# Loops of sixteen tiles, the root moved by one gather, and loads in another order in a graph layer with routed experts

## What was changed

Four things are changed. (1) `Tile.UNROLL` goes from 8 to 16 and `run_steps` writes out 16 steps ahead as before: the loop's body is now 16 steps, it runs twice (steps 16 to 47), and there is one jump back for each stage, ahead of step 32. (2) On POOL the root of tile i-3 stands behind the second gather of tile i instead of the third. (3) At the start SP waits for the stores at once, issues adjacency tiles 1 and 2 and only then the weights; the pairing of the bias moves into step 0 on ACT (behind the sign of tile 1) and on DVE (behind the find of tile 0), and PE waits for weights in step 1 only. (4) w1 and w3 of experts 0 and 1 are loaded in step 64, when all signs are done, with the two blocks of zeros behind them; ACT rounds and DVE splits them ahead of the experts instead of within experts 0 and 1.

```diff
@@ run_steps
-    for j in range(2 * u):
+    for j in range(u):
         step(Tile(0, j), lambda lag, j=j: 0 <= j - lag)
-    with eng.Fori(2, tiles // u - 1) as g:
+    with eng.Fori(1, tiles // u - 1) as g:
...
-        Tile.UNROLL = 8
+        Tile.UNROLL = 16
@@ SP, behind the stores of the layer norm
+            for s in range(LN_OUT):
+                sp.wait_ge(ln_stored[s], 16 * (CHUNKS // LN_OUT))
+            adj_load(Tile(0, 1))
...
+            xn_load(Tile(0, 0))
+            adj_load(Tile(0, 2))
             for dst, src in ((w_line_sb, w_line_t), (w_nb_sb, w_nb_t), (gate_sb, gate_t),
                              (ws1_sb, ws1), (ws3_sb, ws3), (ws2_sb, ws2)):
...
-            sp.dma_start(rows_d[T:T + C, :].rearrange("(p q) n -> p (q n)", p=P), zeros[:, :])\
-              .then_inc(spare_out, 16)
-            sp.dma_start(out[T:T + C, :].rearrange("(p q) n -> p (q n)", p=P), zeros[:, 0:CQ * D])\
-              .then_inc(spare_out, 16)
-            for s in range(LN_OUT):
-                sp.wait_ge(ln_stored[s], 16 * (CHUNKS // LN_OUT))
-            adj_load(Tile(0, 1))
...
             def step(i, valid):
                 if valid(-3):
                     adj_load(i.back(-3))
+                if valid(1) and not valid(0):
+                    sp.wait_ge(sign_done, NT)
+                    for e in range(2):
+                        for part, src in enumerate((w1, w3)):
+                            sp.dma_start(w13_sb[e][:, part, :, :], src[e:e + 1, :, :].rearrange("e (k p) n -> p (e k) n", p=P))\
+                              .then_inc(w13_in[e], 16)
+                    sp.dma_start(rows_d[T:T + C, :].rearrange("(p q) n -> p (q n)", p=P), zeros[:, :])\
+                      .then_inc(spare_out, 16)
+                    sp.dma_start(out[T:T + C, :].rearrange("(p q) n -> p (q n)", p=P), zeros[:, 0:CQ * D])\
+                      .then_inc(spare_out, 16)
@@ POOL, step
-                        if k == 2 and valid(3):
+                        if k == 1 and valid(3):
                             second_root(i.back(3))
@@ ACT, ahead of the steps, and step
-            act.wait_ge(weights_in, 16 * 12)
-            act.activation(bias_high[:, :], bias_sb[:, :], ACT.Copy).then_inc(bias_paired, 1)
-            act.activation(ones_pair[:, :], ones_two[:, :], ACT.Copy).then_inc(bias_paired, 1)
...
                 if valid(-1):
                     sign(i.back(-1))
+                if not i.at_least(1):
+                    act.wait_ge(weights_in, 16 * 12)
+                    act.activation(bias_high[:, :], bias_sb[:, :], ACT.Copy).then_inc(bias_paired, 1)
+                    act.activation(ones_pair[:, :], ones_two[:, :], ACT.Copy).then_inc(bias_paired, 1)
@@ ACT, between tiles and experts
+            for e in range(2):
+                for part in range(2):
+                    round_w13(Tile(0, e), part)
@@ DVE, step (the three operations stood ahead of the steps)
                 elif valid(0):
                     flag_full(i)
+                if valid(0) and not i.at_least(1):
+                    dve.wait_ge(bias_paired, 2)
...
@@ DVE, between tiles and experts, and expert
             compare_ranks(Tile(0, 1))
             make_ids(Tile(0, 1))
+            split_w13(Tile(0, 0))
+            split_w13(Tile(0, 1))
...
-                    for part in range(2):
-                        dve.wait_ge(w13_rounded, 2 * i.n + part + 1)
-                        low_part(w13_low[s][:, part, :, :], w13_high[s][:, part, :, :], w13_sb[s][:, part, :, :])\
-                            .then_inc(w13_split, 1)
+                    if i.at_least(2):
+                        split_w13(i)
@@ PE (these two waits stood ahead of the steps)
                     s4 = t.slot(4)
+                    if not t.at_least(1):
+                        pe.wait_ge(weights_in, 16 * 12)
+                        pe.wait_ge(bias_paired, 5)
```

More of the change, by code:

```diff
@@ L426, in _ @@
             adj_load(Tile(0, 2))
+            for dst, src in ((w_line_sb, w_line_t), (w_nb_sb, w_nb_t), (gate_sb, gate_t),
+                             (ws1_sb, ws1), (ws3_sb, ws3), (ws2_sb, ws2)):
+                sp.dma_start(dst[:, :, :], src.rearrange("(k p) n -> p k n", p=P)).then_inc(weights_in, 16)
+            for r in range(2):
+                for part, src in enumerate((b_line, b_nb, gate_b)):
+                    sp.dma_start(bias_sb[r:r + 1, part * D:min((part + 1) * D, 2 * D + E)],
+                                 src.rearrange("(a n) -> a n", a=1)).then_inc(weights_in, 16)
             def step(i, valid):
@@ L478, in expert @@
                     load_ranks(i.back(-2))
+                s = i.slot(2)
                 if i.at_least(2):
                     sp.wait_ge(w13_split, 2 * (i.n - 1))
[L481 to L484, removed]
+                    for part, src in enumerate((w1, w3)):
+                        sp.dma_start(w13_sb[s][:, part, :, :], src[bass.ds(i.n, 1), :, :].rearrange("e (k p) n -> p (e k) n", p=P))\
+                          .then_inc(w13_in[s], 16)
                 if i.at_least(2):
@@ L731, in _, with round_w13 @@
                .then_inc(totals_out, 16)
+            def round_w13(t, part):
+                act.wait_ge(w13_in[t.slot(2)], 32 * (t.round(2) + 1))
+                act.activation(w13_high[t.slot(2)][:, part, :, :], w13_sb[t.slot(2)][:, part, :, :], ACT.Copy)\
+                   .then_inc(w13_rounded, 1)
+            for e in range(2):
+                for part in range(2):
+                    round_w13(Tile(0, e), part)
             def expert(i, valid):
@@ L756, in expert @@
                     round_hidden(t, 1)
[L757 to L760, removed]
                 if valid(0):
@@ L780, in expert @@
                                        ACT.Copy, scale=w_slot[:, t.slot(4), q:q + 1]).then_inc(e_y_copied, 1)
-                if valid(0) and not valid(2):
-                    round_w13(i, 0)
-                    round_w13(i, 1)
                 if valid(1):
@@ L870, in _ @@
             dve.wait_ge(c_pool, N_POOLC)
[L871 to L875, removed]
-            dve.wait_ge(bias_paired, 4)
-            dve.scalar_tensor_tensor(out=bias_pair[:, :], in0=bias_low[:, :].bitcast(fp32), scalar=second[:, :],
-                                     in1=bias_first[:, :], op0=ALU.mult, op1=ALU.add).then_inc(bias_paired, 1)
             rounds = dve.alloc_register("dve_more_rounds")
@@ L1059, in step @@
                     flag_full(i)
+                if valid(0) and not i.at_least(1):
+                    dve.wait_ge(bias_paired, 2)
+                    dve.tensor_tensor(bias_low[:, :], bias_sb[:, :], bias_high[:, :].bitcast(fp32), ALU.subtract)\
+                       .then_inc(bias_paired, 1)
+                    dve.tensor_scalar(bias_first[:, :], bias_high[:, :].bitcast(fp32), first[:, :], None, ALU.mult)\
+                       .then_inc(bias_paired, 1)
+                    dve.wait_ge(bias_paired, 4)
+                    dve.scalar_tensor_tensor(out=bias_pair[:, :], in0=bias_low[:, :].bitcast(fp32), scalar=second[:, :],
+                                             in1=bias_first[:, :], op0=ALU.mult, op1=ALU.add).then_inc(bias_paired, 1)
                 if valid(3) or valid(4):
@@ L1109, in _, with low_part, split_w13 @@
             make_ids(Tile(0, 1))
+            def low_part(low, high, value):
+                return dve.tensor_tensor(low, value, high.bitcast(fp32), ALU.subtract)
+            def split_w13(t):
+                s = t.slot(2)
+                for part in range(2):
+                    dve.wait_ge(w13_rounded, 2 * t.n + part + 1)
+                    low_part(w13_low[s][:, part, :, :], w13_high[s][:, part, :, :], w13_sb[s][:, part, :, :])\
+                        .then_inc(w13_split, 1)
+            split_w13(Tile(0, 0))
+            split_w13(Tile(0, 1))
             def expert(i, valid):
-                def low_part(low, high, value):
-                    return dve.tensor_tensor(low, value, high.bitcast(fp32), ALU.subtract)
                 def gated(t, j):
```

9 lines of the change are left out of this document (removed).

## What the kernel has to compute

```python
def gnn(X, A):                      # X: 8192 x 256, A: 8192 x 8192 int32, about 2 ones in a row
    keep = (A > 0) & (cumsum(A > 0, axis=1) <= 64)
    cnt = keep.sum(1)
    nb_mean = keep @ X / max(cnt, 1)
    return leaky(X @ W_line.T + b_line) + where(cnt > 0, leaky(nb_mean @ W_nb.T + b_nb), 0)

def moe(x):                         # 64 experts, 8 for a token, at most 512 tokens for an expert
    probs = softmax(x @ gate_w.T + adaptive_bias)
    topw, topi = top_k(probs, 8);  topw /= sum(topw) + 1e-8
    out = sum over a token's experts e of topw * ((silu(x @ w1[e]) * (x @ w3[e])) @ w2[e])
    return out + (silu(x @ ws1) * (x @ ws3)) @ ws2

x = x + gnn(layernorm(x), adj)
x = x + moe(layernorm(x))
```

## Where the time went without the edit

| what | us |
|---|---|
| median of 3 runs (2428.66 to 2432.71) | 2430.06 |
| the profiled execution | 2429.64 |
| its span, first to last instruction | 2427.9 |
| busy in the span: PE, DVE, ACT, POOL | 2072.5, 1792.2, 1499.6, 1351.5 |

### One profiled run, no edit

How to read it: one execution, slowest core, us unless ns; L and a number is a source line. 1 busy time by engine, 2 the same in 40 slices (tenths; PEclk the granted TensorE clock), 3 DMA queues, 4 the chain that set the end, 5 groups by cost and what they waited for, 6 DMA issues and landing times.

```text
span 2427.9 us, 39596 instructions
## 1 busy us (share of the span) xinstructions
PE 2072.5 (85%) x11841; PEld 1685.3 (69%) x11841; DVE 1792.2 (74%) x3458; ACT 1499.6 (62%) x1989; POOL 1351.5 (56%) x1195
## 2 busy tenths in 40 slices
PE   0289669895798398999969999999999999999997
PEld 0266446663566266666648888888888888888886
DVE  5699969897698598999556666766766766666763
ACT  5788468784586387888335555555555555555553
POOL 0366466554465365555326676766655655665664
PEclk9999879997798698999979999999999999999998
DMA  8999659795598297987146666666666666666663
GB/s 344 402 356 338 245 208 345 289 349 197 197 344 307 99 342 301 347 326 279 38 159 152 154 155 162 158 148 159 156 145 161 156 143 161 147 154 161 157 145 35
DMA packets 239553, 523.27 MB, mean 216 GB/s; under 512 B 56230, under 2 KB 158055, under 8 KB 204508
## 3 DMA queue, kind: packets, MB, share of 16 engines
q1 hardware_dynamic: 162060, 428.09, 47.8%
q0 software_dynamic: 77184, 92.56, 20.6%
q10 hardware_dynamic: 80, 0.02, 0.0%
HBM read 510.74 MB, written 63.06 MB: 236 GB/s over the span
## 4 chain that ended last, share of the span: by engine, by line
PE 53%; DVE 21%; issue 10%; POOL 8%; DMA 3%; ACT 2%; POOLq 1%; SPq 1%; DVEq 0%; ACTq 0%
DVE idx L899 16%; PE bank L1306 15%; PE bank L1307 15%; PE bank L1308 15%; POOL near L529 6%; PE bank L1341 2%; PE bank L1234 2%; ACT sign_sb L658 1%; DMA adj_sb<-in_adj 1%; POOL rstd L543 1%; DVE idx_more L928 1%; DVE sign_sb L921 1%; PE bank L1252 1%; DMA near<-xn_d,idx_more 1%; PE bank L1274 1%
## 5 line engine op out<-in xcount | busy, mean ns | idle before, releaser
L529 POOL DMA_INDIRECT near<-xn_d,idx x512 | 526.4, 1028 | 475.6 <-issue 247.6
L899 DVE FIND_INDEX8 idx<-ones,sign_sb 128x8 uint32<-128x8200 bf16 x64 | 556.4, 8694 | 0.0
L658 ACT ACTIVATE sign_sb<-adj_sb,minus_half 128x8192 bf16<-128x8192 int32 x64 | 455.3, 7115 | 111.8 <-DVEq L948 104.9
L603 POOL DMA_INDIRECT gathered<-rows_d,slot_ids x256 | 297.1, 1161 | 378.1 <-DVE slot_ids L1101 243.6
L623 POOL DMA_INDIRECT out<-y_sb,add_ids x256 | 434.7, 1698 | 107.3 <-issue 85.9
L739 ACT ACTIVATE silu<-bank 128x512 f32<-128x512 f32 x256 | 151.8, 593 | 453.4 <-PE bank L1308 453.4
L1306 PE MATMUL bank<-slots_high,w_high 128*128 128x512 f32 x1024 | 407.2, 398 | 11.6 <-issue 9.7
L1308 PE MATMUL bank<-slots_high,w_low 128*128 128x512 f32 x1024 | 400.6, 391 | 0.0
L1307 PE MATMUL bank<-slots_low,w_high 128*128 128x512 f32 x1024 | 400.1, 391 | 0.0
L1120 DVE TENSOR_TENSOR eh_sb<-silu,bank 128x512 f32<-128x512 f32 x256 | 175.4, 685 | 269.4 <-ACT silu L739 269.4
L1114 DVE TENSOR_TENSOR w_low<-w_sb,w_high 128x1024 fp32r<-128x1024 f32 x192 | 234.5, 1222 | 90.2 <-ACT w_high L759 89.4
(11 more groups left out here) (141 smaller groups left out, 3435.4 us busy)
## 6 DMA issues: line engine op xcount, KB each, us to landing
adj_sb<-in_adj SPq DMA_DIRECT2D x256, 1024.0 KB
w_sb<-in_w SPq DMA_DIRECT2D x192, 512.0 KB, 4.2
rows_d<-row SPq DMA_DIRECT2D x64, 160.0 KB
sign_sb<-in_x SPq DMA_DIRECT2D x8, 1024.0 KB, 8.3
xn_d<-adj_sb SPq DMA_DIRECT2D x8, 1024.0 KB, 8.0
xn_sb<-xn_d SPq DMA_DIRECT2D x64, 128.0 KB
near<-xn_d,idx POOLq DMA_INDIRECT x512, 6.0
x_sb<-in_x SPq DMA_DIRECT2D x64, 128.0 KB
```

The lines of the kernel that those rows point to most:

```text
L529: pool.indirect_dma_start(out=out_ap, out_offset=None, in_=xn_d, in_offset=bass.IndirectOffsetOnAxis(idx_ap, 0), bounds_check=T - 1, oob_i ...
L603: pool.indirect_dma_start(out=gathered[s][:, q, :], out_offset=None, in_=rows_d, in_offset=bass.IndirectOffsetOnAxis(slot_ids[t.slot(4)][: ...
L658: act.activation(sign_sb[:, i.slot(2), 0:T], adj_sb[:, i.slot(2), :], ACT.Sign, bias=minus_half[:, :], scale=1.0, accum_out=sign_sum[:, i. ...
L899: dve.max_index(idx[i.slot(4)][:, :], ones8[:, :], sign_sb[:, s, :]).then_inc(idx_ready, 1)
```

## Timing with the edit

Run time went down by 2.5%.

| | before | after |
|---|---|---|
| time, median (runs) | 2429.56 us (2428.66 to 2432.71, 4) | 2367.45 us (2366.91 to 2372.61, 4) |
| ratio, 95% interval | | 0.9747 (0.973 to 0.9764) |
| the profiled execution | | 2372.61 us, span 2370.9, clock 0.956 |
| steady step, written out / in the loop | 14.76 / 14.81 us | 14.23 / 14.29 us |
| the find of tile 63 begins (its `count`) | 1158.35 us | 1115.50 us |

The kernel is 62.1 us faster; 57.6 were forecast, and 2372 lies 4.6 us above the median.

What follows compares the result with a forecast made beforehand. DVE bounds the tile steps (14.11 of 14.76 us), PE the experts. 2429.64 - 23.1 (root) - 21.6 - 9.0 (jumps) - 4.5 (expert weights) + 1.5 (start) = 2372.9, about 1 less beside jumps: 2372 us; range 2358 to 2394.

Steps and rivals of the forecast that it cites:

- root behind the second gather: Tile steps: DVE's wait for POOL's root goes, 19.2 us, plus 3.9 in three twice-searched tiles; 23.1 us gained.
- jumps, tiles and experts: Loop jumps: three fewer among tiles at 7.2 us each, 21.6, and three fewer among experts at 3.0, 9.0.
- expert weights ahead: Turn to the experts: PE's 1.87 us wait for `w_low` goes and expert 0's last gather lands sooner; 4.5 us gained.
- the start: First tiles: finds wait for weights landing behind adjacency, so nothing is gained; 1.5 us lost, bounds -7 and +4.
- rival (a): Steady tile step: another wait, on DMA or PE, replaces the root's; 19.2 us lost, 2392 us; chance 0.12.
- I count 0.40 for each: Tile steps: each of 48 root waits priced at its 0.40 us idle time, 19.2 us, bounds 0 and 24.8.
- I leave the price of the two remaining jumps as it is in the rows: Loop jumps: the remaining tile and expert jumps still cost 7.2 and 3.0 us, despite bodies twice as long.
- Rival (c): Loop jumps: a jump over a body twice as long costs twice as much, 7.2 and 3.0 more, 2382 us; chance 0.1.
- Rival (d): Looped experts: code fetched within a body that no longer fits, 3.0 us for each of 32, 2465 us; chance 0.03.
- Rival (b): Start: weights land beside the adjacency, tile 1's find waits only for its sign; 8.5 us gained, 2364 us; chance 0.15.
- the forecast's bound of +4: Start: upper bound of the loss, in us, if gathers slow both adjacency tiles 1 and 2.

Runs made afterwards that it cites:

- a2_root3: The changed kernel with POOL's root put back behind the third gather; 2405.65 us.
- a1_loop8: The changed kernel with loop lengths alone undone: sixteen tiles and experts written out ahead, loop bodies of eight again; 2392.02 us.
- b3_tile12: The changed kernel with bodies of twelve in the tile loop alone (jumps ahead of tiles 24, 36 and 48), experts' bodies of sixteen kept; 2388.16 us.
- a4_full: The changed kernel with both loops, tiles and experts, written out in full, so no engine jumps back; 2347.16 us.
- e2_dve_out: The changed kernel with the tile loop written out in full on DVE alone, the other engines jumping as before; 2366.73 us.
- e1_pe_out: The changed kernel with the tile loop written out in full on PE alone, the other engines still jumping; 2362.69 us.

## Review

### Why the prediction was right, and where it was wrong

The time came out 4.6 us below the forecast, but the sum is nearer than its terms: two were far off, in opposite directions, and that they nearly cancelled is luck.

| term | forecast | measured by undoing it |
|---|---|---|
| root behind the second gather | -23.1 | -38.2 |
| jumps, tiles and experts | -21.6 - 9.0 = -30.6 | -24.6 |
| expert weights ahead | -4.5 | -3.5 |
| the start | +1.5 | +4.4 |
| together | -56.7 | -61.9 (kernel: -62.1) |

**The root: the mechanism right, the size too small.** The wait is gone and nothing took its place, so rival (a) is out. The step that failed is "I count 0.40 for each": the price of a wait was read from its idle time. `shift` and its neighbours overlap when none of them waits, and the price between starts is 0.52 in the rows of `a2_root3`. From step to step, 49 waits fewer (6 are left after, 55 with the old place) at 0.53 make 26, the three twice-searched tiles gained 1.1 to 1.3 each, as forecast, and the first step with a root 1.3; that is about 31, of 31.5 measured up to the last find. The other 5 to 7 us of the run's difference are mostly the turn to the experts at a lower clock, which also comes with the root in its new place; whether it belongs to a kernel or to one execution of it, no run shows. So about 31 of the 38.2 are shown to be the root's.

**The tile jumps: one step failed.** "I leave the price of the two remaining jumps as it is in the rows" was wrong for both, on opposite sides. Rival (c), at 0.1, came true in the tile loop: 14.1 for 7.2. The four old jumps cost 26.4 together in `a1_loop8`, so three fewer and one twice as dear give back 12 and not 21.6. The expert jumps gave back 11.8 where 9.0 were forecast, which hides 3 of these 9 in the table. The engines' runs show what the price is made of. DVE, ACT and POOL each stall at their own jump, 4.6 to 5.8, 4.7 to 5.1 and 6.2 us; these lie beside one another: without DVE's and PE's, ACT's costs 5.2, and without ACT's too, POOL's costs 0.8. PE's stall of 3 to 5 comes two tiles later and is paid on top. The forecast took the price from DVE's rows at bodies of eight, where one stall hid the others and PE's is not there.

By the Trainium skill (Runtime: NRT & Kernel Launch, section Instruction fetch mechanics) it would be PE's 2048 instructions that decide. That PE's jump becomes dearer, and that a body which stays loaded has no fetch, agrees; the place does not. From the earlier trace rows, 73 products and as many weight loads per tile, a body of twelve is an estimate of 1,750 instructions and of sixteen 2,340, and with PE's waits and register instructions the trace of `b3_tile12` has some 1,880 for twelve tiles; the stall is there in full at twelve (3.98 to 5.04). At eight, some 1,260, PE loads nothing. What sets the point between the two is open.

**The expert jump: cheaper, not dearer.** 1.6 for 3.0; PE's stall there is 1.08 us in one row, where `a1_loop8` has eight rows with 11.0 in all at its four jumps. What makes the tile jump dear adds nothing here, since PE loads the experts' body of eight again already: q8 has 39 packets over the looped experts in `a1_loop8` (1479 to 2066 us) and 31 in the changed kernel (1478 to 2052 us). Eight experts are some 1,880 instructions in the trace, as many as twelve tiles. Why the one jump that is left is cheaper than each of the four is open.

**Rival (d)** is out: the looped experts take 17.94 each, all but the one at the jump, though their code is loaded throughout; and code written out in full has no stalls in the steady steps, in `a4_full` over all 64 tiles and 64 experts.

**The expert weights: right**, 3.5 of 4.5. The gather's wait at `w_slot` went from 7.27 to 1.21, and DVE makes `w_low` while it waits.

**The start: the direction right, stopped one step early.** Tile 1's find was forecast at 94.5 (the terms given, 91, 0.7 and 2, make 93.7) and began at 95.81, tile 3's at 113.4 and began at 114.31. But the sum ended at tile 3. With the finds of tiles 1 to 3 only 9.1 to 9.4 us apart, POOL's eight gathers of 1.30 each fall behind, the first root stands behind them, and `shift` waits 4.13 at tile 4. With the root's place the same as before (`a2_root3`), tile 4 begins 4.9 later than in the kernel before, above the forecast's bound of +4. Rival (b) is out: DVE stood for the bias pair until 93.87.

### What to carry to other kernels

Price a wait by the distance between the starts of its neighbours with and without it, not by the idle time in its row. Each engine stalls at a loop's jump at its own place; where the rows show one engine's stall, another's may lie behind it, and a longer body can bring out one that was not there. In this kernel the loop written out in full was the fastest. When several terms are forecast at once, undo them one by one even though the sum came out: here a miss of 15 us at the root hid one of 9 at the tile jumps.

### What was not expected of the hardware

The turn to the experts, with the early weights, mostly takes one of two lengths. In `a2_root3`, `b3_tile12` and `e2_dve_out` it is 111.7 to 112.6 us from the find of tile 63 to expert 2; in eight others it is 107.3 to 107.6. The granted clock of the last tile step is 0.72 to 0.80 in the long turns and 1.00 in three of the short ones (`a4_full`, `a1_loop8`, `e1_pe_out`). The tile steps ahead of it hardly differ, and what lowers the clock is not settled. The changed kernel's profiled execution, 5 us above its other three, lies between, at 110.0: one expert takes 18.15, at a clock of 0.81, where most runs have 15.55 to 15.59 at this turn. One of its early steps is 1.2 longer too.

GpSimd's stall at a jump (6.22 us ahead of a gather) is the longest and cost the least, 0.8. What can take it up is POOL's idle time ahead of a step's first gather, 3.07 us in the changed kernel (at 426.10), and the root, which is ready 0.79 before it is wanted; that these two do so is argued and not shown.
